# The same kernel with its SBUF tiles in another order: small tiles first, wide tiles at multiples of 2048 bytes

## The chip, the cores and the metric

The kernel runs on the 8 cores of one Trainium2 chip. Each core computes its own 4 of the 32 samples; nothing is passed between cores. The metric is the device time of the slowest core, in microseconds. Before the change it is 169.32 us, the median of three runs (169.23 to 169.91 us).

## The reference

Input `x` has 32 samples of 256 channels by 512 features, `adj` is a 256 x 256 matrix. Two layers follow, each with a layer norm ahead and a residual behind:

```
h = max(layernorm(x), 0)
q, k = wq . h, wk . h                                   # 512 numbers each
att = softmax(leaky_relu(q[None, :] + k[:, None]))      # 512 x 512
x = x + max(adj @ (h @ att.T) + bm, 0)

h = max(layernorm(x), 0)
z_l, z_g, v = h @ W_lang.T, h @ W_grav.T, h @ W_V.T
A_l = max(cosine(z_l, z_l), 0) without its diagonal
A_g = exp(-distance2(z_g, z_g) / (2 sigma^2)) without its diagonal
K = w * rownorm(A_l * adj) + (1 - w) * rownorm(A_g * adj)
x = x + (K @ v) @ W_O.T
```

All of it is float32.

## The kernel before

A sample is held as two tiles of 128 channels (partitions) by 512 features. So that float32 accuracy comes out of faster matmuls, each operand is kept as two tiles of the type fp32r: `_hi` is the rounded value and `_lo` is what the rounding left. The helper `product` (line 245) issues three matmuls for every pair of operands, lo x hi (L249), hi x lo (L250) and hi x hi (L251), into one PSUM bank. ScalarE makes the `_hi` tiles from PSUM, VectorE the `_lo` tiles (`low_part`, L244). The first operand of `nc.tensor.matmul` is the weights, which TensorE loads ahead (PEld in the profile, 128 columns each); the second is the moving one, whose columns stream through. Both are read from SBUF.

Six kinds of matmul matter here:
- first products (`features`): weights `h1`, moving `adj_t`, 258 columns (the last two are wq and wk)
- message products (`high_messages`, `low_messages`, L1264, L1265, L1273): weights `ah`, moving `att`, 512 columns
- W products (`z_product`): weights `w_hi`/`w_lo`, moving `ht_hi`/`ht_lo`, 256 columns
- z products (`y_product`, L1230 and L1231): weights `z_hi`/`z_lo`, moving `z_hi`/`z_half`, 256 columns; z against itself
- mixed values (`mixed_nodes`): weights `ht`, moving the folded weight `wvo` (W_V and W_O multiplied once, at the start, by the fold matmuls), 512 columns
- kernel products (`k_product`): weights `kt`, moving `u`, 512 columns (for the last sample moving `ah`, partly 256 columns).

Beside these TensorE transposes 128 x 128 tiles against `ident` (L1105).

The program is written out by hand for the five engines. Samples pass through in turns: in turn t TensorE does the first layer of sample t, the second layer of sample t - 1 and the last products of sample t - 2, interleaved so that one sample's products run while VectorE and ScalarE work on another's. Each engine runs its instructions in the order of the code and waits on semaphores. SyncE issues the loads and stores: the first sample and the weights at the start, a sample per turn later, and each sample's result when it is ready.

Where the tiles lie in SBUF is set by the order of the lines `x = sb("x", shape)`. Each opens a tile at the next multiple of 32 bytes behind the one before, in every partition alike. The first 16,384 bytes are taken by the system and small constants follow, so that the kernel's tiles begin at 16,512. Before the change they stand in the order in which the program comes to use them, small tiles of 4 to 48 bytes among wide ones of 2,048 to 16,384 bytes.

Of the kernel before, what the change touches and what calls it, by code (L numbers as in the profile page):

```python
# [18 lines left out]
P = 128  # L19
CORES = 8  # L20
F32 = mybir.dt.float32
F32R = mybir.dt.float32r
# [9 lines left out]
def program(nc, x, adj, adj_t, small_in, w_lang_t, w_grav_t, w_fold, out):  # L32


    B, _, CT, D = x.shape
    C = CT * P
    DT = D // P
    assert C == 2 * P and D == 4 * P and B % 2 == 0 and B >= 4

    with ExitStack() as ctx:  # L40
        def sb(name, shape, dt=F32):
            return ctx.enter_context(nc.sbuf_tensor(name, shape, dt))
# [7 lines left out]
        ident = sb("ident", [P, P])  # L50
        ones_col = sb("ones_col", [P, 1])[:]
        minus_half = sb("minus_half", [P, 4])
        adj_off = sb("adj_off", [P, CT, C])
        adj_t_hi = sb("adj_t_hi", [P, CT, C + 2], F32R)
        adj_t_lo = sb("adj_t_lo", [P, CT, C + 2], F32R)
        small = sb("small", [P, 3 * CT + 2])
        wqk = small[:, 0:2 * CT].rearrange("p (t s) -> p t s", t=CT)
        bm_col = small[:, 2 * CT:3 * CT]
        gate = small[:, 3 * CT:3 * CT + 1]
        sigma = small[:, 3 * CT + 1:3 * CT + 2]  # L60
        mix = sb("mix", [P, 4])
        neg_rate = sb("neg_rate", [P, 1])
        w_hi = sb("w_hi", [P, 2, DT, D], F32R)
        w_lo = sb("w_lo", [P, 2, DT, D], F32R)
        wvo_hi = sb("wvo_hi", [P, DT, D], F32R)
        wvo_lo = sb("wvo_lo", [P, DT, D], F32R)

        xs = sb("xs", [P, 2, CT, D])
        x2 = sb("x2", [P, 2, CT, D])
        stats1 = sb("stats1", [P, CT, 6])  # L70
        mv1 = sb("mv1", [P, CT, 2])
        var1 = sb("var1", [P, CT])
        rstd1 = sb("rstd1", [P, CT])
        shift1 = sb("shift1", [P, CT])
        normed = sb("normed", [P, CT, D])
        h1_hi = sb("h1_hi", [P, CT, D], F32R)
        h1_lo = sb("h1_lo", [P, CT, D], F32R)
        ah_hi = sb("ah_hi", [P, DT, C], F32R)
        ah_lo = sb("ah_lo", [P, DT, C], F32R)
        qk = sb("qk", [P, DT, 2])  # L80
        q_part = sb("q_part", [P, 1])
        q_max = sb("q_max", [P, 1])
# [2 lines left out]
        att_a = sb("att_a", [P, DT])  # L85
        att_c = sb("att_c", [P, DT])
        att_r = sb("att_r", [P, DT])
        r_rows = sb("r_rows", [P, D])
        wide_r = sb("wide_r", [P, P])
        wide_cols = sb("wide_cols", [P, P])  # L90
        wide = wide_cols[:, :].rearrange("p (g n) -> p g n", n=DT)
        att = sb("att", [P, DT, D])
        normed2 = att[:, 0:CT, :]
        att_hi = sb("att_hi", [P, DT, D], F32R)
        att_lo = sb("att_lo", [P, DT, D], F32R)
        att_sum = sb("att_sum", [P, D])
        sum_cols = sb("sum_cols", [P, DT])
        inv_cols = sb("inv_cols", [P, DT])
        inv_sum = sb("inv_sum", [P, D])
        msg = sb("msg", [P, CT, D])  # L100
        stats2 = sb("stats2", [P, CT, 6])
        mv2 = sb("mv2", [P, CT, 2])
        var2 = sb("var2", [P, CT])
        rstd2 = sb("rstd2", [P, CT])
        shift2 = sb("shift2", [P, 1])
        ht_hi = sb("ht_hi", [P, 2, DT, C], F32R)
        ht_lo = sb("ht_lo", [P, 2, DT, C], F32R)
        z_hi = sb("z_hi", [P, 2, DT, C], F32R)
        z_lo = sb("z_lo", [P, 2, DT, C], F32R)
        z_half = sb("z_half", [P, 2, DT, C], F32R)  # L110
        y_gram = sb("y_gram", [P, 2, 2, CT, C])
        ys, gram = y_gram[:, 0], y_gram[:, 1]
        cols = sb("cols", [P, 4])
        coef = sb("coef", [P, 4])
        g_bias = sb("g_bias", [P, CT])
        deg = sb("deg", [P, 4])
        lang_grav = sb("lang_grav", [P, 2, CT, C])
        lang, grav = lang_grav[:, 0], lang_grav[:, 1]
        own = lang_grav[:, 0].rearrange("p t (s c) -> p (t s) c", s=2)
        u_hi = sb("u_hi", [P, CT, D], F32R)  # L120
        u_lo = sb("u_lo", [P, CT, D], F32R)
        kt_hi = sb("kt_hi", [P, CT, C], F32R)
        kt_lo = sb("kt_lo", [P, CT, C], F32R)

        bank = ctx.enter_context(nc.psum_tensor("bank", [P, 8, 512], F32))

# [1444 lines left out]
```

## Time and profile before

| | before |
|---|---|
| median of three runs | 169.32 us |
| profiled execution, span of the slowest core | 168.5 us |
| spans of the eight cores | 166.0 to 168.5 us |
| TensorE busy (matmuls / weight loads) | 161.3 us (96%) / 146.2 us (87%) |
| VectorE busy | 141.9 us (84%) |
| ScalarE busy | 85.5 us (51%) |
| GpSimd busy | 22.3 us (13%) |
| read from and written to HBM | 6.82 MB, 2.10 MB |

The span is from the first to the last instruction of the program on a core. A busy TensorE is not TensorE at its peak: matmuls overlap, and each one's end in the profile is modelled. What one costs in a row of them is the distance from its start to the start of the next.

### The profile page before, as it was taken

The numbers are of one execution on the slowest core, as the hardware profiler recorded it, in microseconds if no ns is written. First come the engines' busy times: TensorE is split into PE (matmuls) and PEld (weight loads), VectorE is DVE, ScalarE is ACT, GpSimd is POOL, SyncE is SP. The second block draws the span as 40 slices with busy tenths as digits, with TensorE's granted clock in tenths as the row PEclk, the third lists the DMA queues.
The fourth block names the chain that finished last, engine by engine and source line by source line (L and its number), as shares of the span: only waits on it lengthen the run. The fifth ranks groups of instructions, "written<-read, shape, count | busy, mean of one in ns | idle before, by whom it ended". The sixth has DMA issues, their size and how long they took to land.

```text
span 168.5 us, 2884 instructions; the slowest of 8 cores (166.0 to 168.5 us)
## 1 busy us (share of the span) xinstructions
PE 161.3 (96%) x1081; PEld 146.2 (87%) x1081; DVE 141.9 (84%) x371; ACT 85.5 (51%) x149; POOL 22.3 (13%) x40
## 2 busy tenths in 40 slices
PE   6999999999999999999999999999999999999970
PEld 6998788899989989999889899998898999987660
DVE  0799999699999999999998989979999894159960
ACT  3388829778993525464925135625061546423200
POOL 1303263160030040011000400000004000020000
PEclk9999999999999999999999999999999999999998
DMA  5899501900000030000020000000020000000052
GB/s 125 269 318 282 182 12 24 257 32 6 0 0 4 3 122 0 0 4 2 0 106 22 0 0 0 4 0 0 9 118 4 0 0 4 0 0 0 0 204 49
DMA packets 3325, 9.10 MB, mean 54 GB/s; under 512 B 496, under 2 KB 752, under 8 KB 3312
## 3 DMA queue, kind: packets, MB, share of 16 engines
q1 hardware_dynamic: 3168, 8.91, 17.0%
q8 instruction: 9, 0.15, 0.4%
q14 instruction: 4, 0.03, 0.1%
q10 hardware_dynamic: 144, 0.00, 0.0%
HBM read 6.82 MB, written 2.10 MB: 53 GB/s over the span
## 4 chain that ended last, share of the span: by engine, by line
PE 87%; DVE 8%; issue 1%; POOL 1%; ACT 0%; POOLq 0%; DVEq 0%
PE bank L249 15%; PE bank L251 15%; PE bank L250 15%; PE bank L1105 13%; PE bank L1264 5%; PE bank L1231 5%; PE bank L1230 5%; PE bank L1265 4%; PE bank L1273 4%; PE bank L1288 2%; PE bank L1123 1%; DVE stats L699 1%; PE bank L1132 1%; PE bank L1134 1%; DVE msg L903 1%
## 5 line engine op out<-in xcount | busy, mean ns | idle before, releaser
L249 PE MATMUL bank<-ht_hi,w_lo 128*128 128x256 f32 x120 | 33.9, 282 | 0.0
L251 PE MATMUL bank<-ht_hi,w_hi 128*128 128x256 f32 x120 | 33.3, 277 | 0.0
L250 PE MATMUL bank<-ht_lo,w_hi 128*128 128x256 f32 x120 | 33.3, 277 | 0.0
L249 PEld LDWEIGHTS bank<-ht_hi,w_lo 128*128 128x128 f32 x120 | 22.6, 189 | 0.1
L250 PEld LDWEIGHTS bank<-ht_lo,w_hi 128*128 128x128 f32 x120 | 22.5, 188 | 0.1
L251 PEld LDWEIGHTS bank<-ht_hi,w_hi 128*128 128x128 f32 x120 | 22.5, 188 | 0.0
L531 ACT ACTIVATE z_hi<-bank 128x512 fp32r<-128x512 f32 x16 | 9.4, 589 | 12.0 <-PE bank L251 12.0
L1231 PE MATMUL bank<-z_half,z_hi 128*128 128x256 f32 x64 | 15.5, 283 | 0.0
L1230 PE MATMUL bank<-z_hi,z_lo 128*128 128x256 f32 x64 | 15.5, 283 | 0.0
L391 POOL TENSOR_TENSOR rstd<-var,minus_half 128x2 f32<-128x2 f32 x7 | 5.8, 822 | 62.2 <-DVE var L1038 61.9
L244 DVE TENSOR_TENSOR z_lo<-bank,z_hi 128x512 fp32r<-128x512 f32 x16 | 11.0, 685 | 3.2 <-ACT z_hi L531 2.9
L249 PE MATMUL bank<-wvo_hi,ht_lo 128*128 128x512 f32 x32 | 13.5, 423 | 0.0
L1264 PE MATMUL bank<-att_hi,ah_lo 128*128 128x512 f32 x32 | 12.9, 405 | 0.1
L251 PE MATMUL bank<-wvo_hi,ht_hi 128*128 128x512 f32 x32 | 12.6, 394 | 0.0
L1265 PE MATMUL bank<-att_hi,ah_hi 128*128 128x512 f32 x32 | 12.5, 392 | 0.0
L250 PE MATMUL bank<-wvo_lo,ht_hi 128*128 128x512 f32 x32 | 12.5, 390 | 0.0
L1231 PEld LDWEIGHTS bank<-z_half,z_hi 128*128 128x128 f32 x64 | 12.2, 191 | 0.1
L1230 PEld LDWEIGHTS bank<-z_hi,z_lo 128*128 128x128 f32 x64 | 12.2, 191 | 0.1
L606 ACT ACTIVATE att_hi<-att 128x1024 fp32r<-128x1024 f32 x8 | 8.1, 1054 | 5.9 <-DVE att L923 5.9
L502 ACT ACTIVATE u_hi<-bank 128x512 fp32r<-128x512 f32 x6 | 3.6, 601 | 14.7 <-PE bank L251 14.7
L539 ACT ACTIVATE z_half<-z_hi 128x512 fp32r<-128x512 f32 x16 | 10.1, 634 | 0.5
L557 ACT ACTIVATE y_gram<-bank 128x512 f32<-128x512 f32 x8 | 4.8, 597 | 9.9 <-PE bank L1231 9.7
(201 smaller groups left out, 416.4 us busy)
## 6 DMA issues: line engine op xcount, KB each, us to landing
xs<-in_x SPq DMA_DIRECT2D x3, 512.0 KB, 6.1
y_gram<-in_w_fold SPq DMA_DIRECT2D x2, 512.0 KB, 7.0
y_gram<-in_w_lang_t SPq DMA_DIRECT2D x2, 512.0 KB, 4.9
out_x<-x SPq DMA_DIRECT2D x2, 512.0 KB, 2.8
out_x<-x SPq DMA_DIRECT2D x3, 256.0 KB, 2.6
xs<-in_x SPq DMA_DIRECT2D x2, 256.0 KB, 4.0
lang_grav<-in_w_fold SPq DMA_DIRECT2D x1, 512.0 KB, 9.0
x<-in_w_fold SPq DMA_DIRECT2D x1, 512.0 KB, 10.1
```

The costliest lines, as they stand in the source:

```text
L244: nc.vector.tensor_tensor(lo, full, hi.bitcast(F32), ALU.subtract).then_inc(done, 1)
L249: nc.tensor.matmul(dst, lhs_lo, rhs_hi, start=(begins and n == 0), stop=False)
L250: nc.tensor.matmul(dst, lhs_hi, rhs_lo, start=False, stop=False)
L251: last = nc.tensor.matmul(dst, lhs_hi, rhs_hi, start=False, stop=(ends and n == len(pairs) - 1))
L531: nc.scalar.activation(z_hi[:, w, 2 * h:2 * h + 2, :], bank[:, 4 + 2 * w + h, :].rearrange("p (t c) -> p t c", t=2), ACT.Copy).then_inc(z_ ...
L539: nc.scalar.activation(z_half[:, w, rows, :], z_hi[:, w, rows, :].bitcast(F32), ACT.Copy, scale=0.5).then_inc(z_half_made[w][h], 1)
L606: nc.scalar.activation(att_hi[:, 2 * h:2 * h + 2, :], att[:, 2 * h:2 * h + 2, :], ACT.Copy).then_inc(att_hi_made[h], 1)
L1105: last = nc.tensor.transpose(dst, src, ident[:])
L1230: nc.tensor.matmul(dst, z_lo[:, w, e, nodes], z_hi[:, w, e, :], start=n == 0, stop=False)
L1231: last = nc.tensor.matmul(dst, z_hi[:, w, e, nodes], z_half[:, w, e, :], start=False, stop=n == DT - 1)
L1264: nc.tensor.matmul(dst, ah_lo[:, n, outs], att_hi[:, n, :], start=n == 0, stop=False)
L1265: nc.tensor.matmul(dst, ah_hi[:, n, outs], att_hi[:, n, :], start=False, stop=False)
```

## The change

The declarations of the tiles are put into another order, and a filler of 416 bytes is added. First come `ident` and the small tiles; they end, with the filler, at 18,432 = 9 x 2048. Then come the thirty tiles whose rows are a whole number of 2,048 bytes, so that each begins at a multiple of 2,048. The two transposed adjacency tiles (2,064 bytes each) and two tiles of 512 bytes come last. Views into tiles (`wqk`, `wide`, `ys` and others) are defined below the declarations, with the same slices. Nothing else is changed: the instructions of all five engines stand in the same order, with the same operands, shapes and waits, and all lines behind the declarations move down by three.

```
@@ -50,33 +50,14 @@
...
-        adj_off = sb("adj_off", [P, CT, C])
-        adj_t_hi = sb("adj_t_hi", [P, CT, C + 2], F32R)
-        adj_t_lo = sb("adj_t_lo", [P, CT, C + 2], F32R)
         small = sb("small", [P, 3 * CT + 2])
...
-        w_hi = sb("w_hi", [P, 2, DT, D], F32R)
-        w_lo = sb("w_lo", [P, 2, DT, D], F32R)
...
+        deg = sb("deg", [P, 4])
+        sb("rest_of_row", [P, 104])
+
+        adj_off = sb("adj_off", [P, CT, C])
+        w_hi = sb("w_hi", [P, 2, DT, D], F32R)
+        w_lo = sb("w_lo", [P, 2, DT, D], F32R)
+        wvo_hi = sb("wvo_hi", [P, DT, D], F32R)
+        wvo_lo = sb("wvo_lo", [P, DT, D], F32R)
+        xs = sb("xs", [P, 2, CT, D])
+        x2 = sb("x2", [P, 2, CT, D])
+        normed = sb("normed", [P, CT, D])
+        h1_hi = sb("h1_hi", [P, CT, D], F32R)
...
         kt_hi = sb("kt_hi", [P, CT, C], F32R)
         kt_lo = sb("kt_lo", [P, CT, C], F32R)
+
+        adj_t_hi = sb("adj_t_hi", [P, CT, C + 2], F32R)
+        adj_t_lo = sb("adj_t_lo", [P, CT, C + 2], F32R)
+        wide_r = sb("wide_r", [P, P])
+        wide_cols = sb("wide_cols", [P, P])
+
+        wqk = small[:, 0:2 * CT].rearrange("p (t s) -> p t s", t=CT)
...
```

Where the operands of TensorE's products begin, as the built programs have it, in bytes modulo 512 (each weight tile of 128 columns is 512 bytes long, and 256 moving columns are 1,024 bytes, so the products of one kind share these remainders):

| products | weights before | moving before | weights after | moving after |
|---|---|---|---|---|
| first | 32 | 192, 200, 224, 232 | 0 | 0, 8, 32, 40 |
| fold | 32 | 32 | 0 | 0 |
| message | 32 | 288 | 0 | 0 |
| W | 352 | 32 | 0 | 0 |
| z | 32 | 32 | 0 | 0 |
| mixed values | 32 | 352 | 0 | 0 |
| kernel | 160 | 160 (last sample 32) | 0 | 0 |

Modulo 2,048, `xs` and `x2` begin at 864 before, `att` at 288, `msg` at 352, and all of them at 0 after.

## Rows read from the trace of the kernel before

**Rows 1.** The page: span, busy shares, granted clock by slice, chain of waits by engine.
```profile
span 168.5 us, 2884 instructions; the slowest of 8 cores (166.0 to 168.5 us)
...
PE 161.3 (96%) x1081; PEld 146.2 (87%) x1081; DVE 141.9 (84%) x371; ACT 85.5 (51%) x149; POOL 22.3 (13%) x40
...
PEclk9999999999999999999999999999999999999998
...
PE 87%; DVE 8%; issue 1%; POOL 1%; ACT 0%; POOLq 0%; DVEq 0%
```

**Rows 2.** Timeline of TensorE: start us, us, engine, line, operation, operands, shape.
```profile
64.39 0.28 PE L250 MATMUL bank<-adj_t_lo,h_hi 128*128 128x258 f32 x1
...
67.16 0.28 PE L249 MATMUL bank<-ht_hi,w_lo 128*128 128x256 f32 x1
...
69.77 0.28 PE L251 MATMUL bank<-ht_hi,w_hi 128*128 128x256 f32 x1
...
70.12 0.28 PE L250 MATMUL bank<-ht_lo,w_hi 128*128 128x256 f32 x1
...
74.12 0.28 PE L251 MATMUL bank<-ht_hi,w_hi 128*128 128x256 f32 x1
...
122.55 0.28 PE L251 MATMUL bank<-ht_hi,w_hi 128*128 128x256 f32 x1
122.67 0.28 PE L1230 MATMUL bank<-z_hi,z_lo 128*128 128x256 f32 x1
...
126.39 0.29 PE L1231 MATMUL bank<-z_half,z_hi 128*128 128x256 f32 x1
```

**Rows 3.** Timeline of TensorE: fold, messages (twice), mixed values, all of 512 columns.
```profile
24.29 0.85 PE L1123 MATMUL bank<-ht_hi,z_hi 128*128 128x512 f32 x3
...
30.19 0.39 PE L1134 MATMUL bank<-ht_lo,z_hi 128*128 128x512 f32 x1
...
81.62 0.39 PE L1264 MATMUL bank<-att_hi,ah_lo 128*128 128x512 f32 x1
...
83.21 0.39 PE L1265 MATMUL bank<-att_hi,ah_hi 128*128 128x512 f32 x1
...
84.11 0.40 PE L1265 MATMUL bank<-att_hi,ah_hi 128*128 128x512 f32 x1
...
84.58 0.40 PE L1265 MATMUL bank<-att_hi,ah_hi 128*128 128x512 f32 x1
...
85.73 1.08 PE L1273 MATMUL bank<-att_lo,ah_hi 128*128 128x512 f32 x4
...
94.02 0.40 PE L250 MATMUL bank<-wvo_lo,ht_hi 128*128 128x512 f32 x1
...
97.69 0.40 PE L251 MATMUL bank<-wvo_hi,ht_hi 128*128 128x512 f32 x1
```

**Rows 4.** The chain in order of time (start us, us, what): where it leaves TensorE.
```profile
24.10 1.29 DVE msg L903 x2
...
31.61 1.09 PE bank L1105 x8
...
150.51 0.70 DVE y_gram L831
...
158.11 0.84 PE bank L1105 x4
```

**Rows 5.** Groups by line and form: busy us, mean ns, idle before.
```profile
L1026 DVE TENSOR_TENSOR x<-xs,msg 128x512 f32<-128x512 f32 x8 | 5.5, 684 | 0.9 <-ACT msg L662 0.9
...
L932 DVE TENSOR_TENSOR att_sum<-att 128x512 f32<-128x512 f32 x4 | 2.7, 682 | 0.1
```

**Rows 6.** The page: stores to HBM, count, KB each, median us from issue to landing.
```profile
out_x<-x SPq DMA_DIRECT2D x3, 256.0 KB, 2.6
out_x<-x SPq DMA_DIRECT2D x2, 128.0 KB, 3.6
```

More of the change, by code:

```diff
@@ L52, in program @@
         minus_half = sb("minus_half", [P, 4])
-        adj_off = sb("adj_off", [P, CT, C])
-        adj_t_hi = sb("adj_t_hi", [P, CT, C + 2], F32R)
-        adj_t_lo = sb("adj_t_lo", [P, CT, C + 2], F32R)
         small = sb("small", [P, 3 * CT + 2])
[L57 to L60, printed above, removed]
         mix = sb("mix", [P, 4])
         neg_rate = sb("neg_rate", [P, 1])
-        w_hi = sb("w_hi", [P, 2, DT, D], F32R)
-        w_lo = sb("w_lo", [P, 2, DT, D], F32R)
[L65 to L69, printed above, removed]
         stats1 = sb("stats1", [P, CT, 6])
@@ L74, in program @@
         shift1 = sb("shift1", [P, CT])
[L75 to L79, printed above, removed]
         qk = sb("qk", [P, DT, 2])
@@ L87, in program @@
         att_r = sb("att_r", [P, DT])
[L88 to L96, printed above, removed]
         sum_cols = sb("sum_cols", [P, DT])
         inv_cols = sb("inv_cols", [P, DT])
-        inv_sum = sb("inv_sum", [P, D])
-        msg = sb("msg", [P, CT, D])
         stats2 = sb("stats2", [P, CT, 6])
@@ L105, in program @@
         shift2 = sb("shift2", [P, 1])
+        cols = sb("cols", [P, 4])
+        coef = sb("coef", [P, 4])
+        g_bias = sb("g_bias", [P, CT])
+        deg = sb("deg", [P, 4])
[9 more added lines that the diff above has]
+        h1_hi = sb("h1_hi", [P, CT, D], F32R)
+        h1_lo = sb("h1_lo", [P, CT, D], F32R)
+        ah_hi = sb("ah_hi", [P, DT, C], F32R)
+        ah_lo = sb("ah_lo", [P, DT, C], F32R)
+        r_rows = sb("r_rows", [P, D])
+        att = sb("att", [P, DT, D])
+        att_hi = sb("att_hi", [P, DT, D], F32R)
+        att_lo = sb("att_lo", [P, DT, D], F32R)
+        att_sum = sb("att_sum", [P, D])
+        inv_sum = sb("inv_sum", [P, D])
+        msg = sb("msg", [P, CT, D])
         ht_hi = sb("ht_hi", [P, 2, DT, C], F32R)
@@ L111, in program @@
         y_gram = sb("y_gram", [P, 2, 2, CT, C])
[L112 to L116, printed above, removed]
         lang_grav = sb("lang_grav", [P, 2, CT, C])
-        lang, grav = lang_grav[:, 0], lang_grav[:, 1]
-        own = lang_grav[:, 0].rearrange("p t (s c) -> p (t s) c", s=2)
         u_hi = sb("u_hi", [P, CT, D], F32R)
@@ L123, in program @@
         kt_lo = sb("kt_lo", [P, CT, C], F32R)
+        adj_t_hi = sb("adj_t_hi", [P, CT, C + 2], F32R)
[3 more added lines that the diff above has]
+        wqk = small[:, 0:2 * CT].rearrange("p (t s) -> p t s", t=CT)
+        bm_col = small[:, 2 * CT:3 * CT]
+        gate = small[:, 3 * CT:3 * CT + 1]
+        sigma = small[:, 3 * CT + 1:3 * CT + 2]
+        wide = wide_cols[:, :].rearrange("p (g n) -> p g n", n=DT)
+        normed2 = att[:, 0:CT, :]
+        ys, gram = y_gram[:, 0], y_gram[:, 1]
+        lang, grav = lang_grav[:, 0], lang_grav[:, 1]
+        own = lang_grav[:, 0].rearrange("p t (s c) -> p (t s) c", s=2)
         bank = ctx.enter_context(nc.psum_tensor("bank", [P, 8, 512], F32))
```

## The prediction

> **What bounds the kernel now.** I read the page's busy shares and the 40 slices first, then the chain of waits, and after these the timeline of TensorE, start by start. The slowest core took 168.5 us, the quickest 166.0 us [rows 1]; all do the same work. TensorE is busy for 96% of the span at a granted clock of 0.9 or more of the full 2.4 GHz in all but the last slice, and the chain goes through it for 87% of the span [rows 1]. Two stretches belong to VectorE instead: from 24.10 to 31.61 us (the end of the first message stage) and from 150.51 to 158.11 us (the last kernel matrix) [rows 4]. Outside these, a nanosecond more per matmul is a nanosecond more per kernel.
>
> So I looked at how far apart matmuls of one shape start. The reader is to divide the distance of two rows by the products between them:
> - W products, a tile of W as weights and 256 moving columns: (69.77 - 67.16) / 23 = 113.5 ns; in another stretch (74.12 - 70.12) / 34 = 117.6 ns [rows 2]
> - z products, z against itself, also 256 columns and 128x128 weights: (126.39 - 122.67) / 31 = 120.0 ns [rows 2]
> - first products, 258 columns: (67.16 - 64.39) / 23 = 120.4 ns [rows 2]
> - 512 columns: fold 5.90 / 26 = 226.9 ns; messages 1.59 / 7 = 227.1 and 1.62 / 7 = 231.4 ns; mixed values 3.67 / 16 = 229.4 ns [rows 3].
>
> The step at 122.67 us is the important row. There TensorE goes from W to z products without a pause, and the distance goes from 113 to 120 ns at once and stays there for 32 products [rows 2]. Shape, type, clock, accumulation into half a bank and a new weight tile for each product are the same. What differs is where the operands lie: for the W products weights and moving columns begin 320 bytes apart modulo 512, for the z products 0 apart.
>
> **The change part by part.** No instruction is added, removed or moved, no wait changes, and every DMA keeps its size and its place in its queue; only start addresses change. So the sum has terms only where an address can alter a duration.
>
> *W products.* 384 of them, 96 in each of four passes. 84 stand in three stretches like the slow one (12, 36 and 36 products), 300 in stretches like the fast one. After the change weights and moving columns begin 0 apart modulo 512, as the z products do now. If the relative place sets the distance, they go to 120.0 ns: 300 x 6.5 ns = 1.95 us and 84 x 2.4 ns = 0.20 us, together +2.1 us. All lie on the chain. Bounds: nothing at all, or below nothing, since the 84 could drop to 113.5 ns (-0.35 us).
>
> *z products.* 128; their three tiles move together, so their relative place stays 0: 0. Bounds: -128 x 6.5 ns = -0.8 us if the absolute place counts and the new one is a cheap one; above, 0, since 120 ns is the dearest steady distance of this shape.
>
> *512-column products.* The fold, 0 apart today, has the cheapest distance, 226.9 ns. The messages (256 apart) take 227.1 or 231.4 ns, the mixed values (320 apart) 229.4 ns. All become 0 apart, so I take them to 226.9 ns: about half of the 96 message products save 4.5 ns each (0.2 us), and of 96 mixed products the 72 ahead of 150.51 us save 2.5 ns each (0.2 us): -0.4 us. The last 24 of these, and the 27 fold products from 24.29 to 30.19 us, lie beside VectorE's two stretches and count for nothing. Above: the dearest pair of today starts 0.47 / 2 = 235 ns apart, from 84.11 to 84.58 us [rows 3]. Were all 216 on the chain so (96 messages, 72 mixed values, some 30 of the kernel matrix, 18 of the fold), it would be 216 x 6 ns = +1.3 us.
>
> *First products.* 120.4 ns for moving tiles that begin at four different remainders; they keep four, and the weights go from 32 to 0: 0. Bounds: -0.6 us, some 100 products at 114.4 ns (the 113.5 ns of a W product, for 258 columns); above, 0, as for z.
>
> *VectorE, ScalarE, GpSimd.* VectorE's sum of two rows of one tile, 2048 bytes apart, takes 682 ns; its sum of two tiles that stand 512 apart modulo 2048 takes 684 ns [rows 5]. Equal remainders cost nothing where they already occur, so 0; bounds of +-0.1 us, VectorE's two stretches of together 15 us by half a per cent. The small tiles are packed closer, but their instructions keep sizes and order.
>
> *DMAs.* The loads end under TensorE's work. The last store is bare, but 128 KB land in 3.6 us and 256 KB in 2.6 us [rows 6]: the time isn't set by the bytes, so an aligned source saves little: 0, bounds +-0.2 us.
>
> Sum: +2.1 - 0.4 = +1.7 us; I take +1.5, since a stretch can fall into either of two distances by how it begins, as the W products show. That makes the span 170.0 us on the core shown. The runs' median of 169.32 us stands 0.8 us above that span, which I carry across: 170.8 us.
>
> **The rivals.**
> - *Addresses don't matter, or only reshuffle.* W products show 113.5 and 117.6 ns at the same remainders [rows 2], so how a stretch begins matters beside the address. If it is all, stretches swap: 84 x 4.1 ns = 0.35 us either way, messages 0.2 us: 169.3 us, from 168.7 to 169.9. For it: VectorE's rows show no trace of an address [rows 5]. Against it: 120 ns begins exactly at 122.67 us [rows 2]. The Trainium skill, SBUF — State Buffer, section "Who interferes with whom", states this rival as a rule: only the port pair that VectorE and GpSimd share causes contention, and TensorE never waits on anyone. By that rule the change is worth 0; the trace has 113.5 against 120.0 ns for one shape, and where they come from the rule leaves to something else than contention between engines.
> - *Faster: starts at multiples of 2048 are cheap by themselves.* Today nearly every large tile begins at 32 modulo 64; no W, z, message or mixed product has its operands on a multiple of 64, so the trace can't exclude it. If each shape goes to its cheapest distance: z products -0.8, slow W stretches -0.35, first products -0.6, the last 256-column products -0.1, 512 columns -0.4: -2.25 us, 167.0 us. Beyond that there is a floor: at 2.4 GHz a column per cycle is 106.7 ns for 256 and 213.3 ns for 512 columns, which would be worth 384 x 7.7 + 128 x 13 + 96 x 13 + 216 x 16 ns = 9.3 us: 160.0 us. No row comes near it for these products. The Trainium skill, TensorE: Matmul & The Clock Gate, section "Wait — 56ns, not 53.3ns?", gives N/2.4 + 2.5 ns for matmuls back to back; an estimate by that page is 109.2 and 215.8 ns, some 7 us less than now, 162 us. The rows here stand 4 to 16 ns above it, and whether alignment is the reason no run here shows.
> - *Slower still.* W products at 120 ns and the 512-column ones at 235 ns, because 0 apart is the dear place for these as well: 2.1 + 1.3 = +3.4 us, 172.7 us. It decides from the point where the messages are dearer than the 231.4 ns of their slow stretches. Against it speaks the fold, 0 apart and cheapest [rows 3].
>
> **How the numbers follow.** The forecast has 0.40 (170.8 us, its own range 169.9 to 171.7), no effect 0.25, faster 0.29 (0.08 of it below 165 us), slower still 0.06. The range from 165.0 to 172.3 us leaves out that 0.08 and most of the last. About 0.5%, 0.85 us, is what a measurement of this kernel can tell from no change. Faster by more: 0.29 and 0.01 of the reshuffle, 0.30. Slower by more: 0.38 of the forecast's 0.40 and 0.06: 0.44. Within: 0.26.
>
> **What would show it.** In the changed profile the z products should keep 120.0 ns, and the W products should take 120 ns from their second or third one on; message and mixed products should start 227 ns apart; the chain should still go through TensorE for some 87%, and both VectorE stretches should keep their 7.5 us. The forecast is wrong if the W products stay at 113 ns (then the relative place isn't the cause), and wrong in sign if the z products fall below 120 ns, or any 512-column stretch below 226 ns, which would say that the absolute place counts.

## The result and the profile after

The changed kernel takes 171.44 us (median of four runs, 170.81 to 171.80), beside 169.27 us for the one before in the same session (four runs, 169.05 to 169.91): 1.0113 times as long, 95% interval 1.0081 to 1.0145. It is slower, 2.2 us by the medians. The prediction said 170.8 us; the sign and the main term came out, one term of the sum did not come at all. One run each of two experiments below, at 190.92 and 190.96 us, had one die's cores at a granted clock of 0.81 to 0.89 and is left out of the medians and ratios.

The page of the profile after (span, busy shares, granted clock by slice, chain by engine; it answers to [rows 1]):

```profile
span 169.0 us, 2884 instructions; the slowest of 8 cores (167.3 to 169.0 us)
...
PE 163.0 (96%) x1081; PEld 147.6 (87%) x1081; DVE 142.0 (84%) x371; ACT 85.6 (51%) x149; POOL 22.1 (13%) x40
...
PEclk9999999999999999999999999999999999999999
...
PE 81%; DVE 9%; DMA 5%; issue 1%; ACT 1%; SPq 1%; POOL 0%; DVEq 0%
```

Busy shares and clock are what they were. The two slowest cores' spans, 168.5 and 169.0 us, are only 0.5 us apart, and this is a trap: each holds accidents of one core. The medians of the dies tell more. They were 166.7 and 166.6 us before, and are now (core view, last two lines):

```profile
die 0 (median of its cores): 168.4 us, clock 0.999
die 1 (median of its cores): 168.5 us, clock 1.000
```

That is 1.7 and 1.9 us more, on every die at the same clock. Which accidents they were, the chain of waits shows (start us, us, what; core 7 after):

```profile
2.15 8.62 DMA y_gram<-in_w_fold
10.80 0.64 ACT z_hi L481
...
13.14 0.32 PE bank L1108
...
25.00 1.29 DVE msg L906 x2
...
32.53 1.09 PE bank L1108 x8
...
153.52 0.70 DVE y_gram L834
...
161.12 0.83 PE bank L1108 x4
...
166.23 0.42 DVE x L792
```

On this core a start-up load, the folded weight's, landed at 10.77 us and held up the first conversions, so 5% of the chain is a DMA. A wait for a start-up load is on the chain of five of the eight cores after (3 to 7% of it) and of four before (2 to 7%, not on the core of [rows 4]); the instruction and its place are unchanged, so I take it for scatter of the start. At the other end the core's last piece of work ends at 166.65 us and its span at 169.0, a tail of 2.4 us for the last store; on the core of [rows 4] the last piece ended at 163.65 us and the tail was 4.9 us. So one core's work ended 3.0 us later and its span only 0.5. VectorE's two stretches are 7.53 us (25.00 to 32.53) and 7.60 us (153.52 to 161.12) long; they were 7.51 and 7.60 us [rows 4].

TensorE, start by start (start us, us, engine, line, operation, operands, shape), for the rows that answer to [rows 2]:

```profile
65.86 0.29 PE L253 MATMUL bank<-adj_t_lo,h_hi 128*128 128x258 f32 x1
...
68.63 0.28 PE L252 MATMUL bank<-ht_hi,w_lo 128*128 128x256 f32 x1
...
71.38 0.28 PE L254 MATMUL bank<-ht_hi,w_hi 128*128 128x256 f32 x1
...
71.73 0.28 PE L253 MATMUL bank<-ht_lo,w_hi 128*128 128x256 f32 x1
...
75.80 0.28 PE L254 MATMUL bank<-ht_hi,w_hi 128*128 128x256 f32 x1
...
125.06 0.28 PE L1233 MATMUL bank<-z_hi,z_lo 128*128 128x256 f32 x1
...
128.78 0.28 PE L1234 MATMUL bank<-z_half,z_hi 128*128 128x256 f32 x1
```

Products of one kind that run without a break are called a stretch here. First products (68.63 - 65.86) / 23 = 120.4 ns, as before. W products (71.38 - 68.63) / 23 = 119.6 ns where it was 113.5, and (75.80 - 71.73) / 34 = 119.7 ns where it was 117.6. z products 3.72 / 31 = 120.0 ns, unchanged. The step from 113 to 120 ns at the start of the z products is gone: the W products ahead of them now take what z takes.

The 512-column products, which answer to [rows 3]:

```profile
25.19 0.40 PE L1126 MATMUL bank<-ht_hi,z_hi 128*128 128x512 f32 x1
...
31.10 0.39 PE L1137 MATMUL bank<-ht_lo,z_hi 128*128 128x512 f32 x1
...
83.53 0.39 PE L1267 MATMUL bank<-att_hi,ah_lo 128*128 128x512 f32 x1
...
85.12 0.40 PE L1268 MATMUL bank<-att_hi,ah_hi 128*128 128x512 f32 x1
...
86.02 0.40 PE L1268 MATMUL bank<-att_hi,ah_hi 128*128 128x512 f32 x1
...
87.65 0.63 PE L1276 MATMUL bank<-att_lo,ah_hi 128*128 128x512 f32 x2
...
95.96 0.40 PE L253 MATMUL bank<-wvo_lo,ht_hi 128*128 128x512 f32 x1
...
98.04 0.39 PE L253 MATMUL bank<-wvo_lo,ht_hi 128*128 128x512 f32 x1
...
99.63 0.39 PE L254 MATMUL bank<-wvo_hi,ht_hi 128*128 128x512 f32 x1
```

Fold 5.91 / 26 = 227.3 ns, messages 1.59 / 7 = 227.1 and 1.63 / 7 = 232.9 ns, mixed values 3.67 / 16 = 229.4 ns. These are the four numbers of before within the rows' 10 ns grain. Nothing was saved here.

The mean of the mixed values hides a change, though. In the kernel before, the product at

```profile
96.09 0.39 PE L250 MATMUL bank<-wvo_lo,ht_hi 128*128 128x512 f32 x1
```

parts their stretch into 9 steps of (96.09 - 94.02) / 9 = 230.0 ns and 7 of (97.69 - 96.09) / 7 = 228.6 ns. After the change the 9 steps take (98.04 - 95.96) / 9 = 231.1 ns and the 7 behind them (99.63 - 98.04) / 7 = 227.1 ns. The unrounded starts show what this is. Behind a break or behind products of another kind the steps of 512-column products at 0 apart mostly run through 235, 234, 236, 224, 231, 235, 229, 232 and 231 ns and then stay at 226 and 227, in the mean 226.7 ns; I call the first part the run-in. Before the change the mixed values settled at 226, 229 and 232 ns in turn, in the mean 229. The messages of 231.4 ns before the change are such a run-in too: 235, 233, 236, 224, 231, 236, 228, 233, 230, then 227.

### The profile page after: what moved, and what is told of

It reads as the page before. It is cut to its first block, busy times and chain, and to the rows that moved or that the text cites. A ratio compares the mean times of both kernels' runs of the same rounds, so it can differ in the third digit from the quotient of the medians.

```text
span 168.9 us, 2884 instructions; the slowest of 8 cores (167.3 to 169.0 us)
## 1 busy us (share of the span) xinstructions
PE 162.5 (96%) x1081; PEld 147.3 (87%) x1081; DVE 143.0 (85%) x371; ACT 85.3 (51%) x149; POOL 23.4 (14%) x40
## 4 chain that ended last, share of the span: by engine, by line
PE 79%; DVE 8%; DMA 7%; ACT 2%; SPq 1%; issue 1%; POOL 0%; DVEq 0%
PE bank L252 15%; PE bank L254 15%; PE bank L253 15%; PE bank L1108 8%; DMA x<-in_w_fold 7%; PE bank L1267 5%; PE bank L1234 5%; PE bank L1233 5%; PE bank L1268 4%; PE bank L1276 4%; DVE stats L702 1%; DVE msg L906 1%; SPq L346 1%; DVE x L1029 1%; PE bank L1323 1%
## 5 line engine op out<-in xcount | busy, mean ns | idle before, releaser
L252 PE MATMUL bank<-ht_hi,w_lo 128*128 128x256 f32 x120 | 34.5, 288 | 0.0
L253 PE MATMUL bank<-ht_lo,w_hi 128*128 128x256 f32 x120 | 33.9, 283 | 0.0
L254 PE MATMUL bank<-ht_hi,w_hi 128*128 128x256 f32 x120 | 33.9, 283 | 0.0
L253 PEld LDWEIGHTS bank<-ht_lo,w_hi 128*128 128x128 f32 x120 | 23.0, 192 | 0.1
L254 PEld LDWEIGHTS bank<-ht_hi,w_hi 128*128 128x128 f32 x120 | 23.0, 191 | 0.0
L253 PE MATMUL bank<-wvo_lo,ht_hi 128*128 128x512 f32 x32 | 12.5, 391 | 0.0
```

The source lines that it names most:

```text
L252: nc.tensor.matmul(dst, lhs_lo, rhs_hi, start=(begins and n == 0), stop=False)
L253: nc.tensor.matmul(dst, lhs_hi, rhs_lo, start=False, stop=False)
L254: last = nc.tensor.matmul(dst, lhs_hi, rhs_hi, start=False, stop=(ends and n == len(pairs) - 1))
```

## The experiments

Theory A: TensorE's spacing is set by how far apart the starts of a product's two SBUF operands lie, modulo some power of two. Theory B: each operand's own start sets it (a multiple of 64 against 32 modulo 64). Theory C: something else in the layout slows TensorE. In all edits a `gap_` tile is only a space between two others; no instruction changes. The gap is given in floats of 4 bytes.

**One pair, both ways.** In the changed layout W's weights go back to 320 bytes from their moving columns:

```
+        sb("gap_w_hi", [P, 80])
         w_hi = sb("w_hi", [P, 2, DT, D], F32R)
         w_lo = sb("w_lo", [P, 2, DT, D], F32R)
+        sb("gap_wvo_hi", [P, 48])
         wvo_hi = sb("wvo_hi", [P, DT, D], F32R)
```

> The changed layout, with w_hi and w_lo moved 320 bytes up, so that the W products' weights and moving columns begin 320 bytes apart modulo 512 as they did before the change; everything else stays at multiples of 2048. Theory A (the distance between the two operands' starts modulo 512 sets the spacing): W products go from 120.0 back to 113.5 ns in most stretches, some stretches at 117.6; 300 x 6.5 ns = 2.0 us come back, 171.4 -> 169.4 us (169.1 to 169.8); z products stay at 120.0. Theory B (a start at 32 modulo 64 against one at a multiple of 64 sets it, each operand by itself): W and ht both stay at multiples of 64, so W products stay at 120 ns and the time at 171.4 us. Theory C (something else in the layout, VectorE's or ScalarE's tiles, slows TensorE as a whole): also 171.4 us.

And in the layout before the same pair alone is brought to 0 apart (gaps of 48 and 80 floats at the same two places):

> The layout before, with w_hi and w_lo moved 192 bytes up, to 32 modulo 512, the same as ht; every other tile keeps its remainder modulo 512. Only this one pair becomes 0 apart. Theory A: W products go from 113.5 and 117.6 to 120.0 ns in every stretch, 300 x 6.5 + 84 x 2.4 ns = 2.1 us: 169.3 -> 171.3 us (170.9 to 171.6), which would be the whole of the change. Theory B: weights and moving columns stay at 32 modulo 64, so nothing changes: 169.3 us. Theory C: 169.3 us.

The second measured 171.31 us, 1.0127 times the one before [1.0112, 1.0142]. It is the whole of the change, from one pair of tiles. Its W products on TensorE's timeline:

```profile
67.73 0.28 PE L251 MATMUL bank<-ht_hi,w_lo 128*128 128x256 f32 x1
...
70.48 0.28 PE L253 MATMUL bank<-ht_hi,w_hi 128*128 128x256 f32 x1
...
70.82 0.28 PE L252 MATMUL bank<-ht_lo,w_hi 128*128 128x256 f32 x1
...
74.90 0.28 PE L253 MATMUL bank<-ht_hi,w_hi 128*128 128x256 f32 x1
```

2.75 / 23 = 119.6 ns and 4.08 / 34 = 120.0 ns, although all large tiles still begin at 32 modulo 64. B and C are out for this pair. (This run alone leaves open that W's own start counts. The layout of 96 further down has W where it was before, at 352 modulo 512, and only its moving columns elsewhere, at 0 instead of 32: W takes 117.9 ns there in the mean, not 114.5.)

The first measured 170.27 us (median of four runs), 1.0056 [1.0035, 1.0078]: the sign is A's, the size is not. Expected were 169.1 to 169.8 us. Its timeline says why:

```profile
67.67 0.28 PE L254 MATMUL bank<-ht_hi,w_lo 128*128 128x256 f32 x1
...
70.38 0.28 PE L256 MATMUL bank<-ht_hi,w_hi 128*128 128x256 f32 x1
...
70.72 0.28 PE L255 MATMUL bank<-ht_lo,w_hi 128*128 128x256 f32 x1
...
74.59 0.28 PE L256 MATMUL bank<-ht_hi,w_hi 128*128 128x256 f32 x1
```

The stretch of 24 takes 2.71 / 23 = 117.8 ns, where [rows 2] had 113.5, and the one of 36 takes 3.87 / 34 = 113.8 ns, where they had 117.6. Both distances of before occur again, but other stretches have them. Over all 384 W products the mean is 116.3 ns against 114.5 before: 384 x 1.8 ns = 0.7 us of the 0.95 us (0.56% of 169.19) by which it stays behind.

**Only distances, all of them kept.** The layout before, with 32 bytes ahead of `adj_off`, so that every large tile moves to a multiple of 64 and no distance changes:

```
+        sb("gap_adj_off", [P, 8])
         adj_off = sb("adj_off", [P, CT, C])
```

> The layout before with every tile from adj_off on 32 bytes higher. No distance between two operands changes, but the large tiles go from 32 modulo 64 to multiples of 64. Theory A (only distances between operands count): every stretch keeps its spacing, even which of the W stretches take 113.5 and which 117.8 ns, 169.2 us. Theory B (a multiple of 64 or a start at 32 counts by itself): W, message or mixed stretches change, and the time by 0.3 us or more.

169.47 us beside 169.20, 1.0012 [0.9990, 1.0034]: no clear difference, and W takes 114.6 ns beside 114.5. Of the 13 W stretches 12 keep their spacing within 0.3 ns; the one of 12 products ahead of the third sample's z products goes from 114.0 to 117.7. So B is out for the kernel as a whole, and "every stretch" was a little too strong.

**Other distances.** Six layouts on the changed kernel. Each has another filler and gaps ahead of three to five tiles; this is the one for 64 bytes:

```
-        sb("rest_of_row", [P, 104])
+        sb("rest_of_row", [P, 120])
...
+        sb("gap_att", [P, 112])
         att = sb("att", [P, DT, D])
...
+        sb("gap_z_lo", [P, 16])
         z_lo = sb("z_lo", [P, 2, DT, C], F32R)
...
+        sb("gap_kt_hi", [P, 112])
         kt_hi = sb("kt_hi", [P, CT, C], F32R)
```

> The changed layout with a gap ahead of several tiles, so that the products of each kind except the fold begin 64 bytes apart modulo 512 (W, mixed values, messages, kernel products: one operand at 64, the other at 0; first products: weights at 64 and moving at 0, 8, 32, 40). For z, z_lo and z_half are at 64 and z_hi at 0: the two operands of one product are 64 apart, but the weights loaded while a product streams begin at the same remainder as that product's moving columns. Theory A with a product's own operands: W and z both leave 120.0 ns. Theory A with the next product's weights (loaded while this one streams): W leaves 120 ns, z stays at 120.0. In both, any distance other than 0 gives about 113.5 ns, and the time falls to 169.4 us, to 168.6 if z falls too (128 x 6.5 ns = 0.8 us). Theory B: all stay, 171.4 us.

> The same with 256 bytes apart for W, mixed values, messages, kernel and first products. For z only z_half is moved: the product z_hi x z_half has its operands 256 apart, z_lo x z_hi 0 apart; while z_half streams, weights 256 apart from it are loaded, while z_hi streams, weights 0 apart. Theory A: W 113.5 ns if only 0 apart is dear; 120 ns if the remainder modulo 256 is what counts. z: the distance of starts falls for every second product, and which of the two falls tells whether a product's own weights or the next one's count: mean 117 ns. Messages as before the change (256 apart), 227 and 231 ns. Time 169.4 us, or 171.4 us if modulo 256 counts. Theory B: no change, 171.4 us.

> The changed layout, the operands of each kind except the fold 128 bytes apart modulo 256 (W, messages, first products: weights at 128, moving at 0; mixed values and kernel products: moving at 128; z: z_lo and z_half at 128, z_hi at 0). At 256 apart every spacing was that of 0 apart (W 120 ns, messages 226.7 and 231.3), so the distance counts modulo 256 at most. Theory M128 (it counts modulo 128): W 120, messages 226.7 and 231.3, time 171.2 us. Theory D1 (only 0 is dear for W): W 113.5 and 117.8 as at 64 apart, messages 233.4, time 169.6 us. Theory D2 (the farther from 0 the cheaper for 256 columns): W at 113.5 ns in every stretch, 384 x 6.5 ns = 2.5 us below the changed kernel, 168.9 us.

> The same with 192 bytes, that is 64 bytes the other way round; of z only z_half is moved, so z_lo x z_hi stays 0 apart and z_hi x z_half is 192 apart. If the sign of the distance does not count: as at 64 apart, W 113.5 and 117.8 ns, messages 233.4, time 169.6 us. If it counts, the messages (weights 192 above moving, which is moving 64 above weights) behave as the mixed values did at 64 apart, 229 ns, and the mixed values as the messages did, 233 ns; W then stays in one of its three distances, 169 to 171.4 us. z: 116.7 ns if one of its two products leaves 120.

> The same with 32 bytes modulo 256 for W, messages, mixed values and first products; kernel products 192. z: z_lo at 64, z_half at 192, z_hi at 0, so that both of its products have weights 64 above moving, as the W products before the change, and the weights loaded while a product streams are 0 or 128 apart from its columns. Theory D1: W 113.5 and 117.8 ns already at 32 apart, 169.6 us; if units of 64 bytes count, W stays at 120 ns, 171.2 us. If a product's own operands count, z goes to 113.5 or 117.8 ns; if the next weights count, every second z product stays at 120.

> The same with 96 bytes; z_lo at 192, z_half at 64, z_hi at 0 modulo 256, so both z products have moving 64 above weights. If units of 64 bytes count, W as at 64 apart (113.5 and 117.8 ns, 169.6 us); if the distance counts byte by byte, between 64 and 128 apart. z at 113.5 or 117.8 ns if the sign does not count, 120 if it does.

Each ran once: 169.64 us at 64 bytes, 170.99 at 256, 170.50 at 128, 170.97 at 192, 172.35 at 32 and 170.54 at 96. Single times carry over 2 us of scatter (the kernel before ran from 168.49 to 170.92 us in one session), so these are read by their spacings. The table gives, in ns, the mean distance from one start to the next inside the stretches, the step into a stretch left out, as the median of the eight cores weighted by products:

| apart, bytes | before | 0 (after) | 32 | 64 | 96 | 128 | 192 | 256 |
|---|---|---|---|---|---|---|---|---|
| W | 114.5 (320) | 119.7 | 118.2 | 116.2 | 117.9 | 119.0 | 117.4 | 119.7 |
| messages | 229.6 (256) | 230.5 | 232.9 | 233.5 | 233.7 | 232.4 | 230.5 | 230.1 |
| mixed values | 229.9 (320) | 230.5 | 232.8 | 229.8 | 233.3 | 232.0 | 232.7 | 230.5 |
| kernel products (without the last sample's) | 228.0 (0) | 228.9 | - | 232.0 | 233.9 | 232.0 | 233.1 | 228.9 |

(For 192 the kernel products of the 32-byte layout, also 192 apart, have 233.2.) For W and messages the weights lie above the moving columns by so much, for mixed values and kernel products the moving columns above the weights. Two cautions: each layout moves all kinds at once, so that a stretch is also entered otherwise, and one distance gave W 114.5 ns before and 116.3 in the first experiment, so differences of 2 ns say little. And the 512-column means hold the run-in, which can fill a stretch.

The column of 256 is that of 0 apart, kind by kind. Two rows of each kind in the layout of 256:

```profile
67.74 0.28 PE L255 MATMUL bank<-ht_hi,w_lo 128*128 128x256 f32 x1
...
70.49 0.28 PE L257 MATMUL bank<-ht_hi,w_hi 128*128 128x256 f32 x1
...
82.64 0.39 PE L1270 MATMUL bank<-att_hi,ah_lo 128*128 128x512 f32 x1
...
84.22 0.40 PE L1271 MATMUL bank<-att_hi,ah_hi 128*128 128x512 f32 x1
```

W 2.75 / 23 = 119.6 ns, messages 1.58 / 7 = 225.7 ns (227.1 in the changed kernel, within the grain). So the distance counts modulo 256, not 512, and 320 apart is 64 apart (W 116.3 ns at 320 in the first experiment, 116.2 at 64). M128 falls: at 128 the messages cost 232.4 ns, not the 230.5 of 0. D1 falls too (W takes 118.2 ns at 32 bytes and 119.0 at 128, not only 113.5 and 117.8), and so does D2 (for W 128 is nearly as dear as 0). Units of 64 bytes fall as well: at 32 apart every W stretch has 117.8 to 118.5 ns, not 120. For W the cheap distance is 64 bytes, of those tried; for messages and kernel products it is 0, where they settle at 226.7 ns. In the layout of 64 the messages that took 227.1 ns:

```profile
81.90 0.39 PE L1270 MATMUL bank<-att_hi,ah_lo 128*128 128x512 f32 x1
...
83.54 0.40 PE L1271 MATMUL bank<-att_hi,ah_hi 128*128 128x512 f32 x1
```

take 1.64 / 7 = 234.3 ns. That is the price which the slower rival of the prediction expected of 0 apart; it belongs to 64. The sign counts for two kinds: messages with weights 192 above (64 below) the moving columns took 230.5 ns, as mixed values at 64 did, and mixed values at 192 took 232.7, as messages at 64. The kernel products, dear at both, don't fit this; but one message stretch at 192 also stayed at 233 ns on all eight cores, so that two steady spacings at one distance may occur here as they do for W.

z products, mean over 128: 119.8 ns before, 119.2 with z_lo and z_half at 64, 119.9 with z_half at 256, 116.9 with both at 128, 117.8 with z_half at 192, 118.8 and 117.4 in the layouts of 32 and 96. They leave 120 ns at 128 although the weights loaded while each product streams are then 0 apart from its columns, so those weights alone are not what counts. Nor can one product be named as the dear one: at 128 the two kinds of z product take turns at 113 and 120.5 ns or so by the unrounded starts, and which of the two is the short one differs between stretches, at the same addresses.

**A product's own weights or the next one's?** The layout before, with a gap of 48 floats ahead of `w_lo` and 16 ahead of `wvo_hi`:

> The layout before, but w_lo and w_hi apart: w_hi stays 64 from ht modulo 256, w_lo is 0 from it; the other distances stay. Three products repeat: lo x hi (own weights 0 apart), hi x lo and hi x hi (own weights 64 apart). While hi x hi streams, w_lo is loaded for the next one. If the weights loaded while a product streams are what collides with it, the long distance follows hi x hi; if a product's own weights collide, it follows lo x hi. One of three products dear: mean 113.5 + 6.5 / 3 = 115.7 ns, 384 x 2.2 - 0.35 = about +0.5 us, 169.7 us.

One run, 172.07 us (its core 7 ended with a tail of 4.6 us behind the last piece of work). W took 118.7 ns in the mean and not 115.7. Ten of the 13 stretches run at 117 to 120 ns, and their three kinds of product differ by some 2 ns at most (a stretch of eight products with w_lo alone, in which both the own and the next weights are 0 apart, has 120.3 ns). Three stretches (96 products) have a clear period of three and 122.2 ns, one on all eight cores, one on six, one on four; on the other cores they run at 117.8 ns:

```profile
75.77 0.28 PE L251 MATMUL bank<-ht_hi,w_lo 128*128 128x256 f32 x1
75.88 0.28 PE L252 MATMUL bank<-ht_lo,w_hi 128*128 128x256 f32 x1
76.00 0.29 PE L253 MATMUL bank<-ht_hi,w_hi 128*128 128x256 f32 x1
76.13 0.28 PE L251 MATMUL bank<-ht_hi,w_lo 128*128 128x256 f32 x1
```

From L253 (hi x hi) to the next start there are 0.13 us, from the others 0.11 and 0.12 (127, 118 and 122 ns as the unrounded starts have it). There the long distance follows the product during which w_lo, 0 apart, is loaded. It speaks for the next weights in three stretches; that the same stretches run at 117.8 ns on other cores, and z at 128, speak against them as the only cause. The question stays open.

**A layout that might beat both.** Before, with z at its best distance:

```
+        sb("gap_z_lo", [P, 32])
         z_lo = sb("z_lo", [P, 2, DT, C], F32R)
         z_half = sb("z_half", [P, 2, DT, C], F32R)
+        sb("gap_y_gram", [P, 32])
```

> The layout before, with z_lo and z_half moved 128 bytes up against z_hi; all other remainders modulo 256 stay. At 128 apart z products took 116.7 to 117.1 ns against 119.4 to 120.0 at 0. Theory A (relative place): z falls to about 116.9 ns, 128 x 3 ns = 0.38 us, and the kernel to 168.8 to 169.0 us, 0.2% below the one before; the W, message and mixed stretches that do not follow z keep their spacing. Rival (the gain is given back: VectorE's and ScalarE's work behind z becomes the limit, or a W stretch changes from 113.5 to 117.8 ns because it is entered otherwise): 169.2 to 169.6 us.

and the same with `adj_t` moved too (gaps of 40 floats ahead of `adj_t_hi`, 24 ahead of `small`):

> As with z 128 apart, and adj_t also moved, so that the first products' weights are 64 below moving (192 modulo 256) in place of 96 above. Two of the three first stretches behind the start kept 120 ns at that distance and one fell to 117.7. Theory A: z's 0.38 us, first products 0 to 0.2 us: 168.6 to 168.9 us. Rival: the W stretches that follow first products (24 each in two passes) are entered otherwise and go from 113.4 to 117.8 ns, 48 x 4.4 ns = 0.2 us, or those after them change too: 169.0 to 169.4 us.

The first measured 169.47 us, 1.0030 [1.0003, 1.0058], the second 169.00 us, 0.9986 [0.9950, 1.0022]. Neither beats the kernel before; the first is slower if anything, where theory A had 168.8 to 169.0 us, and the second lies just above its 168.6 to 168.9. z and fold in the first of them:

```profile
24.38 0.40 PE L1125 MATMUL bank<-ht_hi,z_hi 128*128 128x512 f32 x1
...
30.41 0.39 PE L1136 MATMUL bank<-ht_lo,z_hi 128*128 128x512 f32 x1
...
122.75 0.28 PE L1232 MATMUL bank<-z_hi,z_lo 128*128 128x256 f32 x1
...
126.37 0.28 PE L1233 MATMUL bank<-z_half,z_hi 128*128 128x256 f32 x1
```

z falls to 3.62 / 31 = 116.8 ns, as expected, which is 128 x 3 ns = 0.38 us. But the fold, which reads z's tiles as its operands at the start and which I had left out, goes from 226.9 to 6.03 / 26 = 231.9 ns. From the first product to the end of the last, as the median of the eight cores, it is 154.50 us, and 154.40 us with `adj_t` moved, against 154.75 before. These 0.3 us don't show in the time; where the runs lose them isn't settled.

The pair shows something else. In the second of the two only `adj_t` differs, an operand of the first products (these go from 120.4 to 119.3 ns). The W stretch behind the first products, in the first layout and in the second:

```profile
102.20 0.28 PE L251 MATMUL bank<-ht_hi,w_lo 128*128 128x256 f32 x1
...
104.81 0.28 PE L253 MATMUL bank<-ht_hi,w_hi 128*128 128x256 f32 x1
```

```profile
102.09 0.28 PE L253 MATMUL bank<-ht_hi,w_lo 128*128 128x256 f32 x1
...
104.80 0.28 PE L255 MATMUL bank<-ht_hi,w_hi 128*128 128x256 f32 x1
```

2.61 / 23 = 113.5 ns and 2.71 / 23 = 117.8 ns: the W operands' addresses lie equally far apart in both, and what ran ahead of them decided which of the two spacings they got, on all eight cores. In the 36 products behind these it went the other way, 117.8 against 114.0 ns.

## Why the prediction was right, and where it was not

- W products to 120 ns, +2.1 us: right. 119.7 against 114.5 ns over 384 products is 2.0 us, and bringing this pair alone to 0 apart cost 1.27%.
- z products unchanged: right, 120.0 ns. First products unchanged: right in the number, 120.4 ns, but in part by luck. The reason given, that their moving tiles keep four remainders, is not the rule used for W. By that rule their weights went from 56 to 96 bytes above the moving columns to between 0 and 40 below (modulo 256) and the spacing could have changed; that it didn't shows that near 64 apart is not cheap for every kind.
- 512-column products to 226.9 ns, -0.4 us: this step failed. It took the whole stretch to the settled distance of the fold. That 0 apart settles there is right: 226.7 ns after. But the messages, 256 apart, were 0 apart modulo 256 already and had nothing to gain; their 231.4 ns in [rows 3], put down to the address, is the run-in, and it came back. The mixed values did settle some 2.3 ns lower, at 226.7 instead of 229, but their run-in became longer and dearer, and 42 of the 96 stand in stretches of 6 products or fewer. Measured over whole stretches: messages +0.9 ns x 96 = +0.09 us, mixed values +0.6 ns x 96 = +0.06 us, kernel products +0.03 us. The remainders modulo 512 were a choice without a row behind it; the rows of the messages at 256 beside those of the fold at 0, both 227 ns, would have suggested 256.
- +1.5 us taken out of a sum of +1.7, because a stretch can fall into either of two distances: also wrong. The two distances belong to 64 apart; in the changed kernel every W stretch that is long enough settles at 120 ns within some ten products, and the means, without each stretch's first step, lie between 119.2 and 120.0 ns.
- With these two, the sum would have been +2.1 to +2.2 us, 171.4 us. From the first product to the end of the last the median core takes 157.01 us, before 154.75: 2.26 us, and the medians of the runs differ by 2.17.
- VectorE, ScalarE, GpSimd and DMAs at nothing: VectorE's stretches kept their lengths, and the sums of [rows 5] take 683 and 682 ns. "The loads end under TensorE's work" holds for the core of [rows 4], but on four of the eight cores a load stood on the chain before the change already. The chain's share of TensorE, expected at some 87%, is 81% on the core shown because of the late load, and 88% on the cores without one.
- The rival without effect rested on a rule: the Trainium skill, SBUF — State Buffer, section "Who interferes with whom", names the port pair of VectorE and GpSimd as the only place of contention, gives TensorE one read port for the moving operand and one for the weights, independent of each other, and says that PE never waits on anyone. In these runs TensorE's spacing depends on how its two operands lie to each other: bringing one pair from 64 to 0 apart took W from 114.5 to 119.7 ns. The measurement decides. What the rival said of stretches held: one distance has two spacings for W, and a change of layout reshuffles them.
- The faster rival needed multiples of 2048 to be cheap by themselves. No stretch shows that; a shift of the large tiles from 32 modulo 64 to multiples of 64 changed one of 13 W stretches and no time that the runs can tell.

What is shown: the distance between the starts of weights and moving columns modulo 256, with what ran ahead, sets the spacing. What stays open: whether a product's own weights or the next one's count. What is only argued: that the two reads collide inside SBUF. No view shows where a product waits.

## What to carry to other kernels

Where matmuls run back to back and reload weights for each, read the start-to-start distance of each kind, and look at the starts of weights and moving columns modulo 256 beside it; a few nanoseconds per product are a per cent of a kernel that TensorE bounds. No alignment is good for all: in this kernel the W products want their operands 64 bytes apart, z against itself 128, the 512-column messages 0, and tidy multiples of 2048 are a choice of 0 apart for everything. Read a stretch step by step before you take its mean for a property of the address: the first ten products may be a run-in. And when a step of a forecast rests on a modulus, find two rows in the trace that tell that modulus from half of it before the step is given a price.

## What was not expected of the hardware

- The period is 256 bytes: layouts with 0 and 256 apart had W at 119.7 ns both, kernel products at 228.9 ns both.
- At 64 apart W products have two steady spacings, 113.4 and 117.8 ns. Which one a stretch takes is the same on all eight cores in nearly every stretch, is changed by the operands of the products ahead, and holds for up to 60 products.
- The preferred distance differs from kind to kind: 64 bytes cost the messages 233.5 ns where 0 cost 230.5, and gave W 116.2 where 0 gave 119.7. z against itself, as wide as W, was cheapest at 128, 116.8 ns; so the width alone doesn't decide.
- At 0 apart 512-column products settle at 226.7 ns, but behind a break only after up to ten products of 224 to 236 ns.
- Nothing came near a column per cycle: the lowest mean of a W stretch in any layout was 113.3 ns. The Trainium skill, TensorE: Matmul & The Clock Gate, section "Wait — 56ns, not 53.3ns?", gives N/2.4 + 2.5 ns back to back, by estimate 109.2 ns for 256 columns; with new weights for each product no stretch here had it.
